# A second expert stage begun inside the attention before it: a first table of full tiles, and tiles between the steps of the routing tail

## The edit

The two stages become one block without a barrier between them (`phase_experts1` is taken out, its loops are appended to those of the attention). A first table, computed in the step of batch 14 from the counts up to batch 12, names 16 tiles whose 128 rows are all written already; a second table, computed when all batches are counted, names the other 23. The two last steps of the attention's loop are written out, with tiles 0 to 14 between their parts on each engine; the loop of tiles begins at 16. All the padding is issued by SyncE, in the order of the tile loads. The expert stage uses the attention's PSUM banks, and its buffers in SBUF the place of those of the attention's front.

```diff
@@ -36,6 +36,7 @@
 HEAD = 12
+EARLY1, HEAD1, FULL_FROM = 16, 15, B - 4
@@ -535,14 +534,15 @@
-    def __init__(self, nc, g, layer, space):
-        self.g, self.layer = g, layer
-        self.RUN, self.routed, self.dummy, self.rows = ((g["RUN0"], ROUTED0, DUMMY0, g["z0"]), (g["RUN1"], ROUTED1, DUMMY1, g["z1"]))[layer]
-        self.tiles = tiles = TILES0 if layer == 0 else ROUTED1
+    def __init__(self, nc, g, layer, space, name, tiles=None, at=0, full=False, rest_of=None):
+        self.g, self.layer, self.at, self.full = g, layer, at, full
+        self.RUN, self.routed, self.dummy, self.rows = ((g["RUN0"], ROUTED0, DUMMY0, g["z0"]), (g["RUN1"], tiles, DUMMY1, g["z1"]))[layer]
+        self.tiles = tiles = TILES0 if layer == 0 else tiles
         self.layer0 = 1 - layer
+        self.start = rest_of.next_start if rest_of else g["regbase"][:]
         self.E1 = E1 = E + 1
-        sem = lambda n: phase_semaphore(nc, g, f"t{layer}_{n}")
+        sem = lambda n: phase_semaphore(nc, g, f"{name}_{n}")
         left = [(x, 0) for x in space]
@@ -556,6 +556,8 @@
         self.row, self.ex, self.runi = take(tiles), take(tiles), take(E, dt=I32)
+        if full:
+            self.taken, self.next_start = take(E1), take(E)
         self.iotas, self.numbered, self.step, self.run_ready, self.padded, self.ready = (sem(x) for x in ("iotas", "numbered", "step", "run_ready", "padded", "ready"))
@@ -580,7 +582,10 @@
         v.sem_inc(self.run_ready, 1)
-        ch.link(tt(cnt[:], RUN[:], g["regbase"][:], ALU.subtract))
+        if self.full:
+            ch.link(v.scalar_tensor_tensor(cnt[:], RUN[:], float(1 - P), self.start, ALU.add, ALU.subtract))
+        else:
+            ch.link(tt(cnt[:], RUN[:], self.start, ALU.subtract))
         v.wait_ge(self.numbered, 5)
@@ -589,6 +594,10 @@
+        if self.full:
+            ch.link(v.tensor_scalar(self.taken, before[:], float(tiles), float(P), ALU.min, ALU.mult))
+            ch.link(tt(self.next_start, self.taken[:, 1:E1], self.taken[:, 0:E], ALU.subtract))
+            ch.mark(tt(self.next_start, self.next_start, self.start, ALU.add))
         ch.link(v.scalar_tensor_tensor(base[:], before[:], -float(P), base[:], ALU.mult, ALU.add))
@@ -1775,7 +1750,18 @@
         rt = Route(nc, g, on_left(nc, c), "r1", 1, None, None, g["RUN1"], g["z1"], wg)
-        table, dummies_padded = Table(nc, g, 1, [sb("table_space", [P, 2560])[:]]), sem("dummies_padded")
+        full_table = Table(nc, g, 1, [sb("full_table_space", [P, 1024])[:]], "t1_full", tiles=EARLY1, full=True)
+        table = Table(nc, g, 1, [sb("table_space", [P, 1280])[:]], "t1", tiles=ROUTED1 - EARLY1, at=EARLY1, rest_of=full_table)
+        dummies_padded = sem("dummies_padded")
+        with ExitStack() as front_only:
+            before_tiles = on_left(nc, front_only)
+            yk = [before_tiles(f"a1_y_chosen{p}", [P, 2, T, C]) for p in range(2)]
+            ysh = [before_tiles(f"a1_y_shared{p}", [P, T, C]) for p in range(2)]
+            cin = [before_tiles(f"a1_ctx_in{p}", [P, T, DC]) for p in range(2)]
+        ex = Experts(nc, g, on_left(nc, c), 1, out, [[WB], [BC]], [BT, PJ], [SC[:, 0:C], O[:, 0:C]], None)
+        last = B - 1
@@ -1795,6 +1781,11 @@
+        def full_rows_written(eng):
+            for p in range(2):
+                eng.wait_ge(rt.scattered[p], len(range(p, FULL_FROM + 1, 2)) * T * 16)
@@ -1819,12 +1810,24 @@
                         load_ctx(n + 3, 1 - q)
-                over_batches(sp, -4, step, B - 5)
-                table.pad(sp, range(0, E, 2))
+                over_batches(sp, -4, step, B - 5, stop=B)
+                def tile_step(s, q, filling):
+                    ex.sp_step(sp, s, q)
+                sp.wait_ge(s1_turned, B)
+                full_rows_written(sp)
+                sp.wait_ge(full_table.ready, 1)
+                for s in range(-3, 8):
+                    tile_step(s, s % 4, False)
+                table.pad(sp, range(E))
+                for s in range(8, EARLY1 - 3):
+                    tile_step(s, s % 4, False)
                 table.finish(sp)
                 rt.finish(sp, False)
-                sp.wait_ge(biases_in, 32)
                 sp.wait_ge(dummies_padded, 16 * E)
+                sp.wait_ge(table.ready, 1)
+                over_tiles(sp, tile_step, ROUTED1, None, None, EARLY1 - 3, EARLY1)
+                ex.sp_finish(sp)
@@ -1856,13 +1859,21 @@
                         rstd(n + 2)
-                    if isinstance(n, int) and n == B + 1:
+                    if isinstance(n, int) and n == FULL_FROM:
+                        full_table.pool_iotas(pool)
                         table.pool_iotas(pool)
...
                         rt.pool_z_low(pool, n - 1, 1 - q)
-                over_batches(pool, -4, step, B - 5)
+                over_batches(pool, -4, step, B - 5, stop=B + 1)
+                def tile_step(s, q, filling):
+                    ex.pool_step(pool, s, q)
+                for s in range(0, 7):
+                    tile_step(s, s % 4, False)
+                rt.pool_scatter(pool, last, 1)
+                over_tiles(pool, tile_step, ROUTED1, None, None, 7, EARLY1)
@@ -1929,8 +1940,29 @@
                         copy_v(n + 1, 1 - q)
-                over_batches(act, -1, step)
-                table.pad(act, range(1, E, 2))
+                over_batches(act, -1, step, stop=B)
+                def tile_step(s, q, filling):
+                    ex.act_step(act, s, q, filling)
+                def tile(s):
+                    tile_step(s, s % 4, False)
+                full_rows_written(act)
+                act.wait_ge(full_table.ready, 1)
+                act.wait_ge(biases_in, 32)
+                tile(0)
+                rt.act_exp(act, last - 1)
+                tile(1)
+                rt.act_cols(act, last, PT[:].rearrange("p (k s) -> p k s", k=KC))
+                rt.act_z_high(act, last, 1, False)
+                rt.act_tokens(act, last, 1)
+                for s in range(2, 6):
+                    tile(s)
+                rt.act_exp(act, last)
+                for s in range(6, HEAD1):
+                    tile(s)
+                act.wait_ge(table.ready, 1)
+                over_tiles(act, tile_step, ROUTED1, None, None, HEAD1, EARLY1)
@@ -2043,10 +2077,12 @@
                         scales(n)
-                    if isinstance(n, int) and n == B + 1:
+                    if within(n - 2, B):
+                        rt.vector_slots(v, n - 2, q, prefix)
+                    if isinstance(n, int) and n == FULL_FROM + 2:
+                        full_table.vector_numbers(v)
+                        full_table.vector_table(v)
                         table.vector_numbers(v)
-                    if within(n - 2, B):
-                        rt.vector_slots(v, n - 2, q, R[:, 128:128 + (T + 1) * E].rearrange("p (t e) -> p t e", t=T + 1))
                     if within(n + 2, B):
@@ -2055,8 +2091,38 @@
                         router_joint(chains["router"])
-                over_batches(v, -4, step, B - 5)
-                table.vector_table(v)
+                over_batches(v, -4, step, B - 5, stop=B)
+                experts = ex.experts_on(v)
+                run = tile_runner(lambda s, q, filling: ex.vector_step(v, experts, s, q, filling), experts)
+                def tile(s):
+                    run(s, s % 4, False)
+                def beside_next_to_last(i):
+                    if i == 3:
+                        tile(0)
+                def beside_last(i):
+                    if i in (2, 5):
+                        tile(4 + i // 5)
+                def beside_table(i):
+                    tile(8 + i)
+                v.wait_ge(biases_in, 32)
+                rt.vector_choose(v, last - 1, 0, logits, beside_next_to_last)
+                rt.vector_z(v, last, XRTile(g["XR"], last))
+                tile(1)
+                rt.vector_slots(v, last - 1, 0, prefix)
+                tile(2)
+                tile(3)
+                rt.vector_choose(v, last, 1, logits, beside_last)
+                tile(6)
+                rt.vector_slots(v, last, 1, prefix)
+                tile(7)
+                table.vector_table(v, beside_table)
+                for s in range(10, HEAD1):
+                    tile(s)
+                over_tiles(v, lambda s, q, filling: ex.vector_step(v, experts, s, q, filling), ROUTED1, experts, None, HEAD1, EARLY1)
@@ -2156,13 +2222,38 @@
                     if within(n - 2, B):
-                        rt.pe_prefix(pe, n - 2, R[:, 128:128 + (T + 1) * E].rearrange("p (t e) -> p t e", t=T + 1))
+                        rt.pe_prefix(pe, n - 2, prefix)
                     if tail:
...
                         products(n, q)
-                over_batches(pe, -1, step)
+                logits, prefix = R[:, 0:T * E].rearrange("p (t e) -> p t e", t=T), R[:, 128:128 + (T + 1) * E].rearrange("p (t e) -> p t e", t=T + 1)
+                over_batches(pe, -1, step, stop=B)
+                experts = ex.experts_on(pe)
```

(47 more changed lines are left out.)

## The program it belongs to

```python
x = x + jnp.tanh(g_xattn[0]) * _L0_xattn_ref(ctx_768, _layernorm(x), mask, ...)
x = x + jnp.tanh(g_ffn[0]) * _L0_ffn_ref(_layernorm(x), ...)
x = x + jnp.tanh(g_xattn[1]) * _L1_xattn_ref(_layernorm(x), ctx_768, ctx_768, ...)
x = x + jnp.tanh(g_ffn[1]) * _L1_ffn_ref(_layernorm(x), ...)

def _L1_ffn_ref(hidden_states, w_red, wg, W1, b1, W2, b2):      # one expert of 8 for each token
    x = hidden_states.reshape(-1, c)
    wg_n = wg / jnp.maximum(jnp.linalg.norm(wg, axis=1, keepdims=True), 0.0001)
    gates = jax.nn.softmax(x @ w_red @ wg_n.T, axis=1)
    scores, idx = jnp.max(gates, axis=1), jnp.argmax(gates, axis=1)
    h = jax.nn.gelu(expert idx of (x @ W1 + b1), approximate=False)     # width 512
    return (expert idx of (h @ W2 + b2)) * scores[:, None]
```

## Where the time went without the edit

| | |
|---|---|
| times | 1191.26, 1193.88, 1197.06 us |
| the profiled execution | 1191.63 us, its span 1189.8 us, mean granted clock 0.951 |
| busy share of the span | TensorE 87%, weight loads 68%, VectorE 62%, ScalarE 48%, GpSimd 38% |

### Its profile

One profiled execution on the slowest core, in us unless ns is written; L12 is line 12 of the kernel. 1 busy time (PEld: TensorE's weight loads), 2 busy tenths in 40 slices (PEclk: granted clock), 3 DMA queues, 4 the chain that ended last, 5 costly groups with the idle time before them and its releaser, 6 DMA issues. The chain is left out here.

```text
span 1189.8 us, 29445 instructions
## 1 busy us (share of the span) xinstructions
PE 1035.9 (87%) x7991; PEld 813.2 (68%) x7992; DVE 739.5 (62%) x2369; ACT 575.3 (48%) x1315; POOL 448.4 (38%) x549
## 2 busy tenths in 40 slices
PE   2899999999999988999999999938788887189996
PEld 1687777777777876677777777736676676056664
DVE  4567777887777746544444443335888886446665
ACT  3567666566666645444454544313444444033332
POOL 2455666566666442100000000035677774212222
PEclk9899999999999979999999999968989998589999
DMA  4113221122211122554444443235533331444441
GB/s 139 33 53 98 84 64 59 62 70 82 86 61 46 44 90 77 139 124 126 128 127 126 128 115 82 73 112 200 170 112 122 115 109 54 112 105 107 110 111 51
DMA packets 153539, 116.28 MB, mean 98 GB/s; under 512 B 87695, under 2 KB 141249, under 8 KB 153218
## 3 DMA queue, kind: packets, MB, share of 16 engines
q1 hardware_dynamic: 112658, 57.98, 18.2%
q10 hardware_dynamic: 30240, 28.11, 7.8%
q0 software_dynamic: 10576, 29.41, 7.4%
HBM read 51.82 MB, written 45.92 MB: 82 GB/s over the span
## 5 line engine op out<-in xcount | busy, mean ns | idle before, releaser
L1308 PE MATMUL a_out<-a_v_ones,a_probs 128*128 128x65 f32 x1024 | 142.0, 283 | 0.0
L1308 PEld LDWEIGHTS a_out<-a_v_ones,a_probs 128*128 128x128 f32 x1024 | 128.2, 197 | 14.9 <-issue 14.9
L524 POOL DMA_INDIRECT z_rows<-r_z_halves,r_slot_idx x96 | 95.7, 997 | 73.6 <-issue 31.4
L1832 POOL IOTA a_first_numbers<- 128x2 int32 x1 | 0.1, 130 | 298.6 <-POOLq L71 298.6
L876 ACT ACTIVATE a_probs<-a_scores,a_latent_bias,a_k_scales 128x256 f32<-128x256 f32 x128 | 65.4, 561 | 97.2 <-PE a_scores L1294 73.6
L1608 PE MATMUL a_front<-w_high,e_z_cols 128*128 (+1 forms) x416 | 88.7, 315 | 2.6 <-DMA e_z_cols<-z_rows 1.6
L1628 PE MATMUL a_out<-w_high,e_hidden_high 128*128 (+3 forms) x309 | 84.5, 274 | 2.4 <-DVE e_hidden_low L1689 1.8
L1608 PE MATMUL a_scores<-w_high,e_z_cols 128*128 (+1 forms) x408 | 85.9, 312 | 0.8 <-DMA e_z_cols<-z_rows 0.8
L1628 PE MATMUL a_out<-w_high,e_hidden_low 128*128 (+3 forms) x309 | 84.2, 272 | 0.0
L1592 POOL DMA_INDIRECT out_x<-e_y_rows,e_token_numbers x39 | 38.4, 984 | 121.3 <-DVE e_y_rows L1703 120.8
L1628 PE MATMUL a_out<-w_low,e_hidden_high 128*128 (+3 forms) x309 | 84.1, 272 | 0.0
(11 more groups left out here) (350 smaller groups left out, 3117.3 us busy)
## 6 DMA issues: line engine op xcount, KB each, us to landing
y_rows<-e_y_rows ACTq DMA_DIRECT2D x103, 128.0 KB
w_stage<-in_v ACTq DMA_DIRECT2D x64, 128.0 KB, 2.4
w_stage_first<-in_w SPq DMA_DIRECT2D x18, 352.0 KB
a_ctx_in<-in_ctx SPq DMA_DIRECT2D x32, 192.0 KB, 3.2
e_token_rows<-z_rows ACTq DMA_DIRECT2D x39, 129.0 KB, 2.2
residual<-in_x SPq DMA_DIRECT2D x16, 256.0 KB, 2.9
z_rows<-r_z_halves SPq DMA_DIRECT2D x16, 256.0 KB, 2.2
a_y_shared<-y_rows SPq DMA_DIRECT2D x16, 256.0 KB, 2.8
```

Of the source, the lines that this page charges most:

```text
L524: pool.indirect_dma_start(self.rows, bass.IndirectOffsetOnAxis(ap=self.idx[p][:, k, t:t + 1], axis=0), self.zrow[p][:, t, :], None).then_i ...
L1308: ins = pe.matmul(O[t][:, h * (D + 1):(h + 1) * (D + 1)], pm[x][:, jt, t * P:(t + 1) * P], va[p][:, jt, h, :], start=i + x == 0, stop=i + ...
```

## On the chip

About level: a run takes 0.37% less time than it did.

The changed kernel takes 1188.12 us in the median of 18 runs (1183.92 to 1192.04), the kernel before 1192.78 us in 18 runs beside it (1188.27 to 1200.64). The ratio is 0.9963, 95% interval 0.995 to 0.9975: 4.7 us faster, where 14 us were forecast. The profiled execution took 1191.87 us, near the longest of its runs; its span is 1189.8 us, by chance that of the kernel before.

What follows compares the result with a forecast made beforehand. The prediction took the seam between the stages as bound by latency, not by an engine. 26 us gained, less 9 between tiles and 3 for padding, gave 14 off 1193.9 us: predicted 1179 us, range 1169 to 1188.

Steps and rivals of the forecast that it cites:

- The bound of the seam: Between attention and expert stage: latency bounds, not an engine; removing the waits on the path starts tile 0 26 us earlier.
- The first table's price in the attention: In VectorE's step for batch 14, ahead of that batch's residual sum: 6 us, delaying the last batch by as much.
- VectorE is busy for only 30.85 of 50 us beside tiles, so it has room in sum: Routing chains and second table between tiles: only 9 us lost, with TensorE's own 4 us of logits and turns included.
- the worst case of the prediction: Tail links fully exposed, padding stalling loads 9 us, exp/gelu switches and low clock 4 us: near 1200 us; slower: 0.04.
- The padding: SyncE's eight stores between loads of tiles 10 and 11: about 9 us, loads 10 us ahead, about 3 us lost.
- The strongest rival: Tail links exposed (15 us, TensorE's 4), loads stalled 9, switches and clock 4: 32 us back against 26; slower: 0.04.
- the likeliest case: Whole kernel: tail work between tiles only partly exposed, 14 us off 1193.9, about 1180 us; chance of faster 0.89.

## Looking back

### Why the prediction was wrong

**The main cause.** The kernel became 4.7 us faster where 14 us were forecast. The attention and the expert stage overlap as meant, but the tiles between the routing steps run at 5 us instead of 3.4: from VectorE's bias of tile 0 to that of tile 12 pass 60.6 us against 41.0, 19.6 us more, and a loop entry of 1.0 us, which those 41.0 hold, comes later in the changed kernel. The largest part of these 20.6 us, 11.9 us, is VectorE's routing and table work, put between a tile's finished rows and the next tile's bias. A tile is a ring over VectorE and ScalarE: bias, gelu, high half, low half, row steps, next bias, one behind another by program order, 3.40 us in all. In five steps that hold one such piece and nothing else the pieces last 0.59 to 2.63 us and the steps grow by the same, within 0.01 us. One more operation of 0.60 us in that place in each tile of the old kernel made it 1213.8 us, a ratio of 1.016 (1.0135 to 1.0185); directly behind the bias, where VectorE waits 1.25 us for ScalarE, it made no difference, 0.9997 (0.9977 to 1.0017). The rest, by the trace: 3.1 us of table loads on ScalarE, 2.9 us of a wait of TensorE and the half clock behind it, 2.2 us of padding, and 0.5 us that I can't assign.

**The bound of the seam: right.** I said that the stretch between the stages was bound by latency and that its removal lies on the path. Tile 0 starts 26.3 us earlier, counted from VectorE's row maxima of batch 14; 26 were forecast. The first table's price in the attention was forecast at 6 us and is 6.8 (15.9 us between the maxima of two batches, against 9.1).

**"VectorE is busy for only 30.85 of 50 us beside tiles, so it has room in sum": this step failed.** I took the idle share as room and put 9 us, with TensorE's 4 us of logits and turns in it, for all that lies between the tiles; that term measured 18.4 us, the 20.6 without the 2.2 of the padding. Nearly all of the 19 us of idle time is one gap of 1.25 us for each tile, and the loss is decided by where work stands: ahead of the bias it costs all its length, behind the bias an operation of 0.60 us cost nothing, and the longest piece, 2.63 us, moved there made its step 1.2 us longer than a plain one instead of 2.64, the part that the wait doesn't hold. With the pieces moved behind the bias, and TensorE's last prefix sum behind tile 6, tiles 0 to 10 took 40.5 us instead of 51.5 us; the prefix sum moved alone gave 2.4 us of that, so VectorE's order is 8.5 us.

**TensorE's wait for the last choice was in no term of the sum.** TensorE stood 3.37 us at the prefix sum of batch 15, the last one, since its operand came at the end of a choice of experts that VectorE had cut into three with tiles 4 and 5 between, and the next tile's matmuls ran at half clock (0.61 us for one instead of 0.38). Moving the prefix sum behind the next tile took 2.55 us off that step.

**Tables on ScalarE: only in the worst case of the prediction.** Exp among gelus costs four loads of 1.28 us. With gelu in place of exp in the routing of the last two batches the two steps behind them fell by 3.0 us in the trace; the time, 1186.24 us, ratio 0.9945 (0.9923 to 0.9967), is not clear of the changed kernel's 0.9963 (0.995 to 0.9975). The Trainium skill (ScalarE: Activation LUTs, section "What ACT_TABLE_LOAD costs") states about 1283 ns for a load and 1380 ns of drain for every switch. The trace agrees on the load, 1.28 us; a drain of that length doesn't show: at 1025.55 us the load starts 0.02 us behind the end of gelu, which began at 1024.90 and took 0.63 us.

**The padding: of the right size, in part by luck.** I allowed 3 us for eight stores of SyncE between the loads of tiles 10 and 11. The stores delayed the loads and TensorE waited 3.33 us; with two stores behind each load 2.2 us came back in the trace, none that the times can tell (1188.22 us, ratio 0.997, 0.9941 to 0.9999). The allowance was for tiles of 3.4 us, and the tiles ahead took 5: with VectorE's pieces moved behind the bias TensorE reached tile 11 sooner and waited 6.26 us behind the same eight stores.

**The strongest rival had most of the mechanism.** It let every link of the tail be exposed, with the tables and the clock on top, and came to 32 us given back against 26. Measured is 22.5 us: 19.6 between the tiles, 1.0 at the later entry of the loop, 1.9 at the end of the program, which I had not expected. Most of the likeliest case's error is the choice of partial overlap in place of exposure; the rival's sizes were too large, 15 us for VectorE's links where 11.9 show, and 9 us for the padding where 2.2 show.

An occupancy alone would not have told this. The Trainium skill (Perfetto Trace Analysis, section "Identifying the Most-Contended Engine") says to optimize the engine of highest occupancy first, and to judge TensorE by its flops and its weight loads and not by its matmul time. In the tiles of the old kernel the weight loads take 31.6 of 50 us and VectorE 30.9, so by that measure no engine looks full, yet 0.60 us more of VectorE lengthened every tile by 0.60 us. The Trainium skill (Perfetto Trace Analysis, section "Optimization Strategy") also says that interleaving regimes with different bounds may gain. The runs agree: 4.7 us as made, and about 11 us (1192.78 times 1 - 0.9907) with the pieces in the wait and the prefix sum later.

What stays open: the 1.9 us between the last scatter and the end of the span, seen in each changed kernel (14.9 us from the last bias to the end, 13 us in the old kernel), were not taken apart; and whether the gains of the moved pieces and of the spread padding add up was not run.

### What to carry to other kernels

Before work is slipped into an in-order pipeline, write down the ring of one period over all engines, with the start of each operation, and find where in the ring the engine waits; a piece is free only there and only up to that wait, and an idle share says neither. When two stages are merged, look for each operation that waits for another engine's long chain and try it one tile later: the prefix sum moved so gave 2.4 us in the trace. Then look again at what becomes the next wait: with VectorE's pieces moved too, 4.7 of 10.9 us went back to the wait for rows behind the padding.

### What was not expected of the hardware

TensorE's granted clock falls inside the tiles too: in the changed kernel's windows (length, busy us by engine, then clock) it is 0.84 and 0.82 around TensorE's wait of 3.37 us for the last prefix sum and 0.88 at its wait of 3.33 us for the rows of tile 11.

```profile
1040.00:1050.00 10.00, 5.86 (x37) 3.23 (x35) 5.41 (x17) 3.73 (x6) 2.92 (x3) 0.84 0.27 66
1050.00:1060.00 10.00, 8.69 (x50) 5.79 (x49) 4.47 (x16) 3.43 (x5) 1.94 (x2) 0.82 0.25 68
...
1070.00:1080.00 10.00, 5.10 (x27) 3.34 (x28) 5.36 (x15) 2.23 (x4) 1.95 (x2) 0.88 0.75 166
1080.00:1090.00 10.00, 9.91 (x69) 7.00 (x68) 5.74 (x15) 3.34 (x6) 1.95 (x2) 0.95 0.51 119
```

So here a wait of 3.4 us cost more than itself: the first product of the tile behind it took 2.7 us (six matmuls from 1048.22) at half clock where it takes 1.3 at full clock. How much more varies: in the kernel with the padding spread, the wait was as long (3.38 us), but the first two matmuls behind it still ran at full clock (0.39 and 0.38 us), and the step took 6.11 us instead of 6.92. The loop of tiles also has a price that straight code has not: 1.0 us at its entry and 0.15 us at each turn of four tiles, read from the old kernel's steps of 4.44 and 3.55 us; with 0.60 us more of VectorE in each tile, at 4.00 us a tile, the entry took 4.45 us and the turns nothing extra.
